# Vision tower, one layer: the transposed rows of the mix stored as two rounded halves

**Trace summary.** One profiled execution on the slowest core, in us unless ns is written; L12 is line 12 of the kernel. 1 busy time (PEld: TensorE's weight loads), 2 busy tenths in 40 slices (PEclk: granted clock), 3 DMA queues, 4 the chain that ended last, 5 costly groups with the idle time before them and its releaser, 6 DMA issues.

```text
span 2180.1 us, 27500 instructions
## 1 busy us (share of the span) xinstructions
PE 2009.6 (92%) x9540; PEld 1660.8 (76%) x9540; DVE 1249.4 (57%) x2185; ACT 701.3 (32%) x1131; POOL 466.9 (21%) x561
## 2 busy tenths in 40 slices
PE   7999999999999999999999999999998877068887
PEld 7888888888888888888888788888786766057776
DVE  5646556465565657564655646555444898746433
ACT  4422222222222245222222222222323676223433
POOL 3202021020210224220202102021022675213222
PEclk9999999999999999999999999999998988579988
DMA  4233332433324332324334243332453465211111
GB/s 142 86 99 116 109 133 78 145 116 106 128 85 145 116 116 79 135 70 153 116 107 136 68 145 115 114 118 77 142 174 126 165 222 203 92 39 58 46 45 46
DMA packets 84529, 245.77 MB, mean 113 GB/s; under 512 B 11456, under 2 KB 23744, under 8 KB 84416
## 3 DMA queue, kind: packets, MB, share of 16 engines
q1 hardware_dynamic: 80320, 231.78, 31.8%
q0 software_dynamic: 4096, 12.59, 1.9%
HBM read 189.81 MB, written 54.53 MB: 112 GB/s over the span
## 4 chain that ended last, share of the span: by engine, by line
PE 77%; DVE 7%; issue 6%; POOL 4%; ACT 3%; DMA 3%; SPq 1%; DVEq 0%; ACTq 0%; POOLq 0%
PE bank L629 33%; PE bank L644 32%; PE bank L679 3%; PE bank L1540 3%; PE bank L1520 2%; DMA piece<-scratch_mnT 1%; DMA taken<-scratch_rows,top_rows 1%; POOL out L1384 1%; POOL taken L1379 1%; PE bank L601 1%; DVE scrap L1018 1%; PE bank L575 1%; PE bank L585 1%; PE bank L767 1%; PE bank L1509 1%
## 5 line engine op out<-in xcount | busy, mean ns | idle before, releaser
L493 DVE SCALAR_TENSOR_TENSOR work<-bank,d_col,gate 128x512 f32<-128x512 f32 x512 | 384.1, 751 | 601.1 <-PE bank L644 586.8
L644 PE MATMUL bank<-x_hi,kt 128*128 128x512 f32 x2048 | 724.5, 396 | 3.7 <-DVE work L493 3.6
L392 ACT ACTIVATE p_hi<-work 128x512 fp32r<-128x512 f32 x512 | 324.3, 633 | 1069.2 <-PE bank L629 1032.7
L644 PEld LDWEIGHTS bank<-x_hi,kt 128*128 128x128 f32 x2048 | 384.3, 188 | 93.1 <-DVE work L493 4.8
L629 PE MATMUL bank<-p_hi,v_hi 128*128 128x512 f32 x1024 | 407.0, 397 | 0.5 <-ACT yT L354 0.4
L629 PE MATMUL bank<-p_hi,v_lo 128*128 128x512 f32 x1024 | 404.3, 395 | 0.0
L629 PE MATMUL bank<-p_lo,v_hi 128*128 128x512 f32 x1024 | 403.4, 394 | 0.0
L644 PE MATMUL bank<-x_lo,kt 128*128 128x512 f32 x1024 | 400.6, 391 | 0.0
L481 DVE TENSOR_TENSOR p_lo<-work,p_hi 128x512 fp32r<-128x512 f32 x512 | 367.9, 718 | 28.8 <-ACT p_hi L392 28.6
L534 POOL TENSOR_SCALAR spread<-mv 128x4 f32<-128x4 f32 x16 | 4.9, 309 | 1128.7 <-DVE mv L445 1128.7
L629 PEld LDWEIGHTS bank<-p_hi,v_hi 128*128 128x128 f32 x1024 | 192.2, 188 | 51.2 <-DVE p_lo L481 5.3
(11 more groups left out here) (222 smaller groups left out, 2458.6 us busy)
## 6 DMA issues: line engine op xcount, KB each, us to landing
gate<-in_gateT SPq DMA_DIRECT2D x256, 512.0 KB, 3.5
work<-in_xT SPq DMA_DIRECT2D x32, 512.0 KB, 4.2
scratch_rows<-room SPq DMA_DIRECT2D x16, 1024.0 KB, 4.5
scratch_h<-work SPq DMA_DIRECT2D x16, 512.0 KB, 3.0
scratch_mn<-mn_sb SPq DMA_DIRECT2D x16, 512.0 KB, 6.8
scratch_mnT<-mnT_sb SPq DMA_DIRECT2D x16, 512.0 KB, 3.0
gate<-scratch_mn SPq DMA_DIRECT2D x16, 512.0 KB, 4.2
piece<-scratch_mnT SPq DMA_DIRECT2D x16, 512.0 KB, 6.9
```

Of the source, the lines that this page charges most:

```text
L392: nc.scalar.activation(p_hi[:, i % 2, :], p32[:, i % RP, :], ACT.Copy).then_inc(hi_done, 1)
L493: nc.vector.scalar_tensor_tensor(p32[:, i % RP, :], S[i % 2][:, :], d_col[:, i:i + 1], gate[:, g % RG, j, :], ALU.add, ALU.mult).then_inc( ...
L644: mm = pe.matmul(S[i % 2][:, :], w, x, start=n == 1, stop=n == 3 * KD)
```

**Timings so far.**

| | us |
|---|---|
| three runs | 2178.31, 2183.39, 2178.18; median 2178.31 |
| the profiled execution | 2181.8, span 2180.1 |
| PE busy | 2009.6 (92%) |
| DVE busy | 1249.4 (57%) |
| ACT busy | 701.3 (32%) |
| POOL busy | 466.9 (21%) |

**Task.**

```python
# tokenizer
q = x @ Wq + bq; k = x @ Wk + bk; v = x @ Wv + bv
y = einsum(gate * einsum('btd,bsd->bts', q, k), v) @ Wo + bo
h = where(y >= 0, y, a * y)
# layer 0, attention: 8 heads of 32, over the two images s, t
mn = layernorm(layernorm(h)) * gamma + beta
q, k, v = mn @ Wq, mn @ Wk, mn @ Wv
g = sigmoid(mn @ Wg + bg)
att = softmax(einsum('slhc,tlhc->sth', q, k) * scale)       # summed over all tokens l
h = h + (einsum('sth,tlhc->slhc', att, v) * g) @ Wo + bo
# MLP: n = layernorm(h); w = n @ wr + br; the top 2047 rows of each image by w
h = h + n;  for those rows: + w * (gelu(n @ w1 + b1) @ w2 + b2)
```

**Change tried.**

`keep_mnT` writes the rounded `mT_hi` instead of `mnT_sb`; two tiles later VectorE computes `mT_lo` from the same bank (`low_mnT`, two instructions of 128 x 512). SyncE stores both, when the low half is there, into two DRAM tensors. The mix loads both halves directly into the two-buffer tiles `m_hi` and `m_lo`, four transfers a chunk; its splits on ScalarE and GpSimd and the buffer `m32` are gone. SyncE's wait before these loads is now for the gates of chunk c - 1, TensorE's is for the loads themselves.

```diff
-        mnT_sb = sb(nc, ctx, "mnT_sb", [P, KD, CH])
+        mT_hi, mT_lo = (sb(nc, ctx, n, [P, KD, CH], F32R) for n in ("mT_hi", "mT_lo"))
...
-            def store(Q, b, c, sem, ready, count, tile, dram):
+            def store(Q, b, c, sem, ready, count, *pairs):
                 sp.wait_ge(ready, (Q + 1) * count)
-                sp.dma_start(dram[b, c], tile).then_inc(sem, 16)
+                for tile, dram in pairs:
+                    sp.dma_start(dram[b, c], tile).then_inc(sem, 16)
...
-                      (NG - 1, st_mnT, mnT_ok, 2, mnT_sb[:, :, :], scratch["mnT"]))
+                      (NG - 1, st_mnT, mnT_lo_ok, 2, (pr.last_mnT[0], scratch["mT_hi"]), (pr.last_mnT[1], scratch["mT_lo"])))
...
             def keep_mnT(Q):
-                past(act, st_mnT, Q * 16)
+                past(act, st_mnT, Q * 32)
                 act.wait_ge(mn_turned, Q + 1)
                 for m in range(KD):
-                    nc.scalar.activation(mnT_sb[:, m, :], TR[2 + m][:, :], ACT.Copy).then_inc(mnT_ok, 1)
+                    nc.scalar.activation(mT_hi[:, m, :], TR[2 + m][:, :], ACT.Copy).then_inc(mnT_hi_ok, 1)
...
+            def low_mnT(Q):
+                past(dve, st_mnT, Q * 32)
+                for m in range(KD):
+                    dve.wait_ge(mnT_hi_ok, Q * 2 + m + 1)
+                    nc.vector.tensor_tensor(mT_lo[:, m, :], TR[2 + m][:, :], mT_hi[:, m, :].bitcast(F32),
+                                            ALU.subtract).then_inc(mnT_lo_ok, 1)
...
+                            if i == KEEP_MN + 2:
+                                low_mnT(M - 1)
...
+                if is_last(c):
+                    low_mnT(END - 1)
...   start_mix
-            sp.dma_start(M["m32"][:, b], scratch["mnT"][b, 0]).then_inc(m_ld, 16)
+            for x in ("hi", "lo"):
+                sp.dma_start(M["m_" + x][:, 0, b].bitcast(F32), scratch["mT_" + x][b, 0]).then_inc(m_ld, 16)
...
-        pool.wait_ge(hi_ok, 1)
-        nc.gpsimd.tensor_tensor(M["m_lo"][:, 0], M["m32"], M["m_hi"][:, 0].bitcast(F32), ALU.subtract).then_inc(lo_ok, 1)
...
-        act.wait_ge(m_ld, 32)
-        nc.scalar.activation(M["m_hi"][:, 0], M["m32"], ACT.Copy).then_inc(hi_ok, 1)
...   mix
-            def load_m(c):
+            def load_m(c, h):
+                past(sp, gg, c * 4 - 4)
                 for b in range(2):
-                    sp.dma_start(m32[:, b], scratch["mnT"][b, c]).then_inc(m_ld, 16)
+                    for m, x in ((m_hi, "hi"), (m_lo, "lo")):
+                        sp.dma_start(m[:, h, b].bitcast(F32), scratch["mT_" + x][b, c]).then_inc(m_ld[h], 16)
...
-                    sp.wait_ge(lo_ok, c + 1)
-                    load_m(c + 1)
+                    load_m(c + 1, 1 - h)
...
-            def split(c, h):
-                act.wait_ge(m_ld, (c + 1) * 32)
-                nc.scalar.activation(m_hi[:, h], m32[:, :, :, :], ACT.Copy).then_inc(hi_ok, 1)
...
-            def split(c, h):
-                pool.wait_ge(hi_ok, c + 1)
-                nc.gpsimd.tensor_tensor(m_lo[:, h], m32[:, :, :, :], m_hi[:, h].bitcast(F32), ALU.subtract).then_inc(lo_ok, 1)
...
-                    pe.wait_ge(lo_ok, c + 1)
+                    pe.wait_ge(m_ld[h], (c - h) * 32 + 64)
```

More of the change, by code:

```diff
@@ L278, in load_x @@
                 sp.dma_start(x32[h], ins["xT"][b, c]).then_inc(sem, 16)
[L280 removed]
+            def store(Q, b, c, sem, ready, count, *pairs):
                 sp.wait_ge(ready, (Q + 1) * count)
[L282 to L286 removed]
+                for tile, dram in pairs:
+                    sp.dma_start(dram[b, c], tile).then_inc(sem, 16)
+            stores = ((max(NG // 2, 6), st_h, hb_ok, TPC, (h_sb[:, :, :], scratch["h"])),
+                      (max(NG * 5 // 8, 6), st_mn, mn_ok, TPC, (mn_sb[:, :, :], scratch["mn"])),
+                      (NG - 1, st_mnT, mnT_lo_ok, 2, (pr.last_mnT[0], scratch["mT_hi"]), (pr.last_mnT[1], scratch["mT_lo"])))
             def load_gate(c, M, g):
@@ L579, in turn_mn @@
             def turn_mn(Q):
-                past(pe, mnT_ok, Q * 2)
+                past(pe, mnT_lo_ok, Q * 2)
                 pe.wait_ge(mn_ok, (Q + 1) * TPC)
@@ L692, in start_mix @@
     nc, ins, D, KD, END = pr.nc, pr.ins, pr.D, pr.KD, pr.B * pr.NC
-    (ld, made, whi, wlo, m_ld, hi_ok, lo_ok, vv, gg) = (pr.sem(n) for n in (
-        "hw_ld", "hw_made", "hw_hi", "hw_lo", "mx_m_ld", "mx_hi_ok", "mx_lo_ok", "mx_vv", "mx_gg"))
+    (ld, made, whi, wlo, m_ld) = (pr.sem(n) for n in ("hw_ld", "hw_made", "hw_hi", "hw_lo", "mx_m_ld0"))
     head = D // pr.H
@@ L710, in _ @@
         sp.dma_start(W2["br"][:, :], ins["ffn_br"].partition_broadcast(P)).then_inc(ld, 16)
[L712 to L715, removed]
+        sp.wait_ge(pr.sem("mnT_lo_ok"), END * 2)
+        for x, tile in zip(("hi", "lo"), last_mnT):
+            sp.dma_start(scratch["mT_" + x][pr.B - 1, pr.NC - 1], tile).then_inc(pr.sem("st_mnT"), 16)
+        for n, count in (("st_h", 16), ("st_mn", 16), ("st_mnT", 32)):
+            sp.wait_ge(pr.sem(n), count * END)
     @block.gpsimd
@@ L746, in _ @@
     def _(pe):
-        pe.wait_ge(lo_ok, 1)
+        pe.wait_ge(m_ld, 64)
         pe.wait_ge(wlo, 2)
         pe.wait_ge(pr.sem("h_ok"), END * 2)
-        pe.wait_ge(pr.sem("mnT_ok"), END * 2)
+        pe.wait_ge(pr.sem("mnT_lo_ok"), END * 2)
         values_and_gates(pr, pe, W2, M, 0, 0)
@@ L849, in mix @@
     with ExitStack() as ctx:
-        m32, m_hi, m_lo, V, GB = (M[n] for n in ("m32", "m_hi", "m_lo", "V", "GB"))
+        m_hi, m_lo, V, GB = (M[n] for n in ("m_hi", "m_lo", "V", "GB"))
         og_hi, og_lo = (sb(nc, ctx, n, [P, 2, 2, KD, CH], F32R) for n in ("og_hi", "og_lo"))
@@ L861, in mix @@
         scrap, w_now = sb(nc, ctx, "scrap", [P, D]), sb(nc, ctx, "w_now", [P, 2, TPC])
-        (m_ld, hi_ok, lo_ok, vv, gg, t_ok, g_ok, o_ok, og_ok, ogh_ok, ogl_ok, op, h2_ok, st_ok, mv_ok,
+        (vv, gg, t_ok, g_ok, o_ok, og_ok, ogh_ok, ogl_ok, op, h2_ok, st_ok, mv_ok,
          sp_ok, rs_ok, rs2_ok, sh_ok, xn_ok, w_ok, w_kept, power_ok, raw_ld) = (pr.sem("mx_" + n) for n in (
-            "m_ld", "hi_ok", "lo_ok", "vv", "gg", "t_ok", "g_ok", "o_ok", "og_ok", "ogh_ok", "ogl_ok", "op",
+            "vv", "gg", "t_ok", "g_ok", "o_ok", "og_ok", "ogh_ok", "ogl_ok", "op",
             "h2_ok", "st_ok", "mv_ok", "sp_ok", "rs_ok", "rs2_ok", "sh_ok", "xn_ok", "w_ok", "w_kept", "power_ok", "raw_ld"))
         xn_ok = [xn_ok, pr.sem("mx_xn_ok1")]
-        h_ld = [pr.sem(f"mx_h_ld{h}") for h in range(2)]
+        h_ld, m_ld = ([pr.sem(f"mx_{n}{h}") for h in range(2)] for n in ("h_ld", "m_ld"))
         st_x = [[pr.sem(f"mx_st_x{s}{h}") for h in range(2)] for s in range(2)]
@@ L959, in step @@
                     blend(c, 0)
-                if within(c, -1):
-                    split(c + 1, 1 - h)
                 if within(c):
@@ L1606, in build @@
         with ExitStack() as phase:
-            piece, late = sb(nc, phase, "piece", [P, 2 * TPC * width]), sb(nc, phase, "late", [P, 8 * CH])
-            M = {"m32": piece[:, :].rearrange("p (b k t) -> p b k t", b=2, k=KD),
-                 "V": banks[4:6], "GB": banks[6:8]}
+            late = sb(nc, phase, "late", [P, 8 * CH])
+            M = {"V": banks[4:6], "GB": banks[6:8]}
             M["m_hi"], M["m_lo"] = (halves[:, i * 2 * n:(i + 1) * 2 * n].rearrange(
```

14 lines of the change are left out of this document (7 added, 7 removed).

**Predicted.** The tokenizer's matmuls had no time to give; in the mix TensorE waited 32.4 us for VectorE's `mixed`. Gains of 29.5 (mix) + 0.4 (seam) = 29.9 us took the median 2178.3 to 2148.4, say 2149; 8-in-10 range 2138 to 2164.

**Effect.** The edit saved 1.4% of the run time.

The changed kernel took 2149.37 us (median of 4 runs, 2148.68 to 2150.99) beside 2178.68 for the kernel before (4 runs, 2178.18 to 2183.39): a ratio of 0.9859, with a 95% interval of 0.9846 to 0.9871. The forecast was 2149.

What follows compares the result with a forecast made beforehand.

Steps and rivals of the forecast that it cites:

- The pace: Mix: time per chunk between second `mixed` calls falls from 23.5 to 19.7 us, over five periods.
- The cycle: Mix: VectorE's route and moments, GpSimd's scale and gate product, ScalarE's high half, norm and blend total 19.7 us.
- The step of chunk 7: Mix of the kernel before: the one step without a split, 19.7 us, taken to show the new period.
- The floor beneath it: Mix: TensorE itself needs 17.0 us per chunk at its full pace.
- the 3.8 us: Mix: a split's cost per chunk, from ScalarE's load wait and copy, GpSimd's subtract and VectorE's stretched low half.
- The start: Start of the mix: `mixed`(2,1) at 1708.9 against 1722.79, so 13.9 us early.
- the 0.4 of the seam: Between tokenizer and mix: the first rows' split goes, so TensorE starts the mix 0.4 us earlier.
- Cost 0: Mix loads: doubling them to 2.10 MB per chunk costs nothing, with 2.3 us to spare.
- 355 GB/s: Mix loads: the queue's rate when busy, giving 17.7 us for a chunk's 6.3 MB, under 19.7.
- rival (a): Mix: less contention loosens the cycle to TensorE's 17.0 us per chunk, 14 us more gain, 2135 us; chance 0.08.
- A gain is excluded: Tokenizer: no time gained, since nothing is taken from TensorE or VectorE; cost 0, fully exposed 21 us.
- 5.4: Tokenizer: the store of the transposed rows leaves about 5.4 us later, at cost 0.

Runs made afterwards that it cites:

- norm first: The changed kernel with ScalarE's norm(c-2,1) put ahead of its high(c,0): 2134.01 us, ratio 0.9787; the same exchange on the old split with the earlier load: 2161.24 us.
- the late load with its copy: The changed kernel with the old load behind the store and ScalarE's waiting copy of 128x2048 put back, without the subtract: 2166.38 us.
- the run with more bytes: The changed kernel with the high halves loaded once more into an unread tile, 1.05 MB more in each chunk: 2149.01 us.
- fewer bytes: The changed kernel with norm(c-2,1) ahead of high(c,0) and low halves loaded for chunks 0 and 1 only: 2135.89 us.
- the tokenizer's part alone: The kernel before with the new tokenizer, which makes and stores two halves, and the old mix: 2177.16 us, ratio 0.9986.

**Why the prediction was right, and where it was not.**

**The pace (19.7 forecast, 20.1 measured).** Five periods were to take 98.6 us and took 100.7. The cycle is the one named: in the step ahead of (4,1) it reads 9.2 (route and moments, 1726.12 to 1735.34) + 3.2 (scale) + 1.6 (until the high half) + 1.9 (high) + 3.9 (norm) + 0.7 (blend) = 20.6, against 8.3 + 3.3 + 2.8 + 4.5 + 0.8. The 0.9 us more are in VectorE's part, 0.6 of them a wait for issue ([0.58 <-issue] at 1732.21); the other four steps take 19.9 to 20.2. Exchanging two calls in that cycle and nothing else brought 13.7 us of pace, which shows that it bound. The step of chunk 7 in the trace of before was a good stand-in, 0.4 us per chunk too fast. The floor beneath it was a little low too: TensorE alone took 17.4 a chunk where it had no gap, against the 17.0 of the prediction.

**What made the 3.8 us.** The prediction put ScalarE's wait, the subtract and the stretched low half in one row, as if they added up. The runs part them. The ring through the load, with the copy and the subtract as links of it, made 23.4, and 22.5 in the first steps without the subtract. With the load issued earlier and every instruction kept, the old split runs at 20.1, on VectorE's work with the stretched low half; with the subtract gone as well, 20.1 remains, on the cycle of the changed kernel. So opening the ring alone gives all 13.6 us of the pace, and taking out the 7 x 6.5 us of instructions on top of that gives none. In the changed kernel the removed instructions matter only in the head, and as the room for what norm first then takes: 2161.2 with the split, 2134.0 without.

**The start.** Counted from TensorE's first values, (0,1), (1,1) and (2,1) came at 26.4, 40.5 and 59.3 us. The forecast has 26.4, 40.9 and 59.8: its 1675.5, 1690 and 1708.9 were worked out with the first values at 1649.1, and the 0.4 of the seam was added afterwards. The head shrank by 14.3, against 13.9. Against the changed kernel, copy and subtract without the load's wait cost the head 5.1 (64.5), and the late load with its copy cost 6.1 (65.5); in the kernel before, the load's order by itself was worth 1.9. These don't add up to 14.3, and no run parts the rest. TensorE's granted clock from 1640 to 1700 us, 0.94 against 0.89 before, may have a share in it.

**The loads.** Cost 0 was right, no wait of TensorE for them appears. The reason was too narrow: 355 GB/s is not a limit of the queue. It moved 404 GB/s over 30 us in the run with more bytes, and 421 in single slices of 4.5 us of the changed kernel. The Trainium skill, page "DMA: Bandwidth & Descriptors", section "Specifications", which gives about 358 GB/s as the share of a core, was cited against rival (a). In this case's traces it is no ceiling for stretches of that length; over five periods the most was 359 GB/s, with norm first at 17.4 us a chunk, and with fewer bytes (298 GB/s) the pace was the same, so the queue didn't bind there either. Rival (a)'s time, 2135 at TensorE's own pace, was the right price for that state; it needed the order on ScalarE changed, not less contention.

**Tokenizer and seam.** "A gain is excluded" failed. In the four traces with the old tokenizer TensorE's first values of the mix start at 1648.7 to 1649.7, in the ten with the new one at 1644.9 to 1646.8: some 3 us, which the run with the tokenizer's part alone confirms. In the profiled pair it is 2.3. At the seam itself 0.5 went, against 0.4: TensorE's [0.54 <-issue] of the earlier trace rows is gone, and L742's 4.77 too. The store of the transposed rows left 6.5 us later (510.40 against 503.92), where 5.4 was forecast, and TensorE waited for no load there.

**The sum.** So of the 29.3 some 2 to 3 stood in no term, and the pace fell short of its term by 2.1 (13.6 for 15.6), while the head gave 0.4 more; these partly offset each other. The profiled pair, from which these terms are read, lies 32.2 us apart in device time (2181.8 and 2149.6), since that execution of before lay 3.1 above its median. The median came out 0.4 from the forecast; that it came so near is in part luck, since single terms were off by 2 to 3.

**What to carry to other kernels.**

A load that an in-order engine waits for, issued behind a store that depends on that engine's later work, makes a ring through the DMA's landing time; look for it when the period exceeds every engine's work, and try the issue order first, since it needs no new data layout. Removing work from engines that are half idle gives what the ring allows and no more: find what binds next before counting, another ring or an engine's own work. Then look for an engine that waits for one thing with the work for another, already released, behind it in its list; here the exchange of two calls gave 15 us on top of the change, and nothing before it.

**What the runs showed of the hardware.**

In all four traces with the old tokenizer TensorE waits 1.6 to 2.1 us near 1211 us for L493, and in none with the new one. VectorE's timeline of before around it, then the same place after:

```profile
1207.25 0.69 DVE L481 TENSOR_TENSOR p_lo<-work,p_hi 128x512 fp32r<-128x512 f32 x1 [0.77 <-ACT p_hi L392]
1213.39 0.75 DVE L493 SCALAR_TENSOR_TENSOR work<-bank,d_col,gate 128x512 f32<-128x512 f32 x1 [5.44 <-issue]
```

```profile
1208.62 0.69 DVE L489 TENSOR_TENSOR p_lo<-work,p_hi 128x512 fp32r<-128x512 f32 x1 [0.77 <-ACT p_hi L393]
1209.49 0.75 DVE L501 SCALAR_TENSOR_TENSOR work<-bank,d_col,gate 128x512 f32<-128x512 f32 x1 [0.17 <-DVE p_lo L489]
```

VectorE stands 5.44 us with nothing in the profile that it waits for. With two instructions more per chunk in its list this isn't there. From 1202 to 1218 us the instruction queue q14 moves 3 packets in each of the four traces with the old tokenizer and none in any of the ten with the new one. That points at the loading of instructions, but no run here shows it to be the cause. If it is, it is a gain that belongs to this program's layout and not to the idea of the change.

GpSimd's subtract of 128x2048 took 3.60 us with one tile as both inputs and output, and 4.63 with two input tiles and a rounded output; no run parts the two differences. VectorE's low half beside it took 3.10 and 4.07 to 4.14 (1.26 alone), and ended each time 1.15 us after the subtract had, as did the 5.25 of the earlier trace rows.
